# Down products of the expert passes one entry further behind their up products

**Profiler page.** How to read it: one execution, slowest core, us unless ns; L and a number is a source line. 1 busy time by engine, 2 the same in 40 slices (tenths; PEclk the granted TensorE clock), 3 DMA queues, 4 the chain that set the end, 5 groups by cost and what they waited for, 6 DMA issues and landing times.

```text
span 464.1 us, 8977 instructions
## 1 busy us (share of the span) xinstructions
PE 371.1 (80%) x2632; PEld 327.0 (70%) x2632; DVE 265.4 (57%) x732; ACT 232.3 (50%) x441; POOL 266.6 (57%) x363
## 2 busy tenths in 40 slices
PE   0798897945999989988997787977797968876692
PEld 0697585634787777658897686966686968876692
DVE  3987899734888786624654453544444545443441
ACT  1798532223567565325764463655554646463340
POOL 3769998472556555615565555545564655655454
PEclk9999999696999999999998997999998979989887
DMA  7999999931233133846655544545533434332220
GB/s 206 310 335 334 329 250 294 241 107 46 101 107 116 69 105 113 275 123 164 168 169 153 165 140 139 150 147 150 149 108 105 130 104 124 88 91 80 65 64 6
DMA packets 64286, 70.98 MB, mean 153 GB/s; under 512 B 6098, under 2 KB 59102, under 8 KB 64240
## 3 DMA queue, kind: packets, MB, share of 16 engines
q1 hardware_dynamic: 54112, 48.70, 39.5%
q0 software_dynamic: 8672, 21.19, 12.8%
q10 hardware_dynamic: 1456, 0.53, 0.5%
HBM read 28.54 MB, written 43.04 MB: 154 GB/s over the span
## 4 chain that ended last, share of the span: by engine, by line
PE 53%; issue 15%; DVE 13%; another core or an unknown queue 5%; ACT 4%; POOL 3%; DMA 2%; ACTq 2%; SPq 0%; DVEq 0%; POOLq 0%
PE psum L1639 13%; PE psum L1626 5%; PE psum L1628 5%; PE psum L1627 5%; PE psum L1616 5%; PE psum L1604 3%; PE psum L1337 2%; PE psum L1508 2%; PE psum L1446 2%; DVE hT L1274 2%; PE psum L1390 2%; PE psum L1428 1%; POOL by_lower L526 1%; DMA bias_row<-in_L_attn_gate_b 1%
## 5 line engine op out<-in xcount | busy, mean ns | idle before, releaser
L1639 PE MATMUL psum<-w_expert,hT 128*128 x560 | 84.3, 293 | 33.7 <-DVE hT L1274 26.2
L534 POOL DMA_INDIRECT by_upper<-row x70 | 68.9, 985 | 63.5 <-DVE row L1282 43.0
L548 POOL DMA_INDIRECT out<-row x70 | 68.8, 983 | 58.7 <-DVE row L1282 36.8
L1639 PEld LDWEIGHTS psum<-w_expert,hT 128*128 128x128 f32 x560 | 74.8, 205 | 38.4 <-issue 38.0
L526 POOL DMA_INDIRECT by_lower<-rows,slot_u x64 | 63.4, 990 | 51.0 <-DVE rows L952 34.1
L1626 PE MATMUL psum<-xT_high,w_now 128*128 128x256 f32 x232 | 72.6, 313 | 10.9 <-issue 10.7
L1274 DVE TENSOR_TENSOR hT<-relu,psum 128x512 f32<-128x512 f32 x58 | 39.9, 688 | 63.1 <-issue 18.6
L745 ACT ACTIVATE w_now<-w_split 128x1024 fp32r x58 | 61.3, 1059 | 19.5 <-PE psum L1628 15.5
L1628 PE MATMUL psum<-xT_high,w_now 128*128 128x256 f32 x232 | 67.7, 292 | 0.3 <-issue 0.3
L1627 PE MATMUL psum<-xT_low,w_now 128*128 128x256 f32 x232 | 67.7, 292 | 0.0
L1282 DVE SCALAR_TENSOR_TENSOR row<-psum,row 128x128 f32<-128x128 f32 x140 | 43.5, 346 | 40.1 <-PE psum L1639 22.3
(11 more groups left out here) (256 smaller groups left out, 705.4 us busy)
## 6 DMA issues: line engine op xcount, KB each, us to landing
by_lower<-blank SPq DMA_DIRECT2D x1, 10140.0 KB, 35.3
by_upper<-blank SPq DMA_DIRECT2D x1, 10062.0 KB
row<-by_lower SPq DMA_DIRECT2D x29, 260.0 KB
row<-by_upper SPq DMA_DIRECT2D x29, 258.0 KB
rows<-in_L_attn_x SPq DMA_DIRECT2D x8, 512.0 KB, 8.5
row<-by_lower SPq DMA_DIRECT2D x12, 130.0 KB
row<-by_upper SPq DMA_DIRECT2D x12, 129.0 KB
by_upper<-row POOLq DMA_INDIRECT x70
```

The source lines that it names most:

```text
L534: pool.indirect_dma_start(by_upper, bass.IndirectOffsetOnAxis(ap=row[:, q, k, SLOT_UP:SLOT_UP + 1].bitcast(U32), axis=0), row[:, q, k, 0:R ...
L548: pool.indirect_dma_start(out_rows, bass.IndirectOffsetOnAxis(ap=row[:, q, k, TOKEN:TOKEN + 1].bitcast(U32), axis=0), row[:, q, k, BASE], ...
L1639: last = pe.matmul(psum[:, 4 + n % 2, k * D:(k + 1) * D], hT[:, n % 3, f, k * P:(k + 1) * P], weights, start=(f == 0), stop=(f == FB - 1))
```

**Old kernel.**

| | before |
|---|---|
| median of 3 runs | 461.53 us (460.81 to 467.66) |
| the profiled execution | 465.88 us, its span 464.1 us |
| granted TensorE clock, mean | 0.938 |
| PE busy | 371.1 us (80%) |
| PEld busy | 327.0 us (70%) |
| DVE busy | 265.4 us (57%) |
| ACT busy | 232.3 us (50%) |
| POOL busy | 266.6 us (57%) |
| DMA | 70.98 MB, mean 153 GB/s |

**Computes.**

```python
x = layernorm(x0)                                  # x0: 8 x 1024 x 128, f32
# attention branch: linear attention with a gated key
q, k, v = split(ln(x) @ qkv_w + qkv_b); k = k * sigmoid(ln(x) @ gate_w + gate_b)
q, k = elu(q) + 1, elu(k) + 1
attn = tril(q k^T) v / (sum(q * cumsum(k)) + eps)
# expert branch: 8 experts, two per token, chosen by a Sinkhorn router
gates = sinkhorn((x @ router_w.T + router_b) / temp, 3 rounds)
g = relu(x @ wg[e]);  p = x @ wp[e];  y_e = (g * p) @ wo[e]      # wg, wp 128 x 256, wo 256 x 128
out = x0 + attn + (x + sum over the top two e of gate_e * y_e)
```

**Patch.** In the loop of a pass the down product that stood behind the up product of entry n + 2 was that of entry n + 1; it is now that of entry n. VectorE's row update moves with it. The loops run one step longer, so that the last entry still comes. ScalarE's loop has the longer range too, in which its last step does nothing.

```diff
@@ scalar
-                for i in range(-2, NE - 1):
+                for i in range(-2, NE):
@@ vector
-                for i in range(-2, NE - 1):
+                for i in range(-2, NE):
                     n = n0 + i
                     if a == 0 and i == 7:
                         divide_expert(E - 1)
                     if i + 2 < NE:
                         product(n + 2)
-                    if 0 <= i + 1 < NE:
-                        save_y(n + 1)
+                    if i >= 0:
+                        save_y(n)
                     if i + 4 < NE:
                         rest_xT(n + 4)
@@ tensor
-                for i in range(-2, NE - 1):
+                for i in range(-2, NE):
                     n = n0 + i
                     if i + 2 < NE:
                         up(n + 2)
-                    if 0 <= i + 1 < NE:
-                        down(n + 1, expert(a, i + 1))
+                    if i >= 0:
+                        down(n, expert(a, i))
                     if i + 4 < NE:
                         turn_row(n + 4)
```

**After the run.** Run time went up by 1.4%.

The changed kernel takes 472.13 us (median of 26 runs, 467.3 to 476.21). The kernel before, in as many runs beside it, takes 465.74 us (460.81 to 473.04). The ratio is 1.0142, with a 95% interval of 1.0109 to 1.0174: 1.4% slower, some 6.6 us. Some executions fall into a slower state: medians are of all runs, while ratios, intervals and the traces compared here are of fast ones alone.

The account below looks back on a forecast made before the run. From about 230 us to the end TensorE was taken to set the pace. 461.5 us minus 3 gained on waits plus 1.5 lost at the pass ends gave 460 us, 8 times in 10 between 453 and 466.

Parts of the forecast that it names:

- The wait for hT vanishes from the down product: From about 230 us on, most of TensorE's 26.2 us of waits for hT ahead of L1639 should vanish there.
- It comes back ahead of the up product, for the turned rows: The wait moves to TensorE's next up product, which needs its turned rows' low part, written by VectorE from 306.17 to 306.59.
- Ten to twelve waits give back 0.2 to 0.4 us each, 2 to 4 us in all: Up products in the passes could start slightly earlier, some 0.2 us in the wait followed; 2 to 4 us saved in all.
- the sum: Whole kernel: 461.5 us, minus 3 gained on waits, plus 1.5 lost at the pass ends, gives 460 us.
- Each pass ends with one more entry to save, 1 to 2 us in all: At the seam and kernel end, three entries' updates remain instead of two, about one 985 ns scatter later; costs 1 to 2 us.
- The slower side: GpSimd falls behind by one pair of scatters in each pass, 467 us: Rows saved later delay GpSimd some 2.6 us twice, nothing won on TensorE: 467 us; slower by over 2% had chance 0.05.
- The range, 453 to 466 us: Whole kernel: forecast 460 us, 8 times in 10 between 453 and 466; within 2% had chance 0.83.

**Why the prediction was wrong.**

The main cause of the outcome: the waits that the change was to fill are not made by the distance between up and down product, but by GpSimd's row scatters, during which TensorE's completion signals reach the other engines up to about 5 us late. Moving the down product only moves the wait, and TensorE's waits grew from 42.1 to 48.2 us. With the scatters of the second pass left out, the kernel took 431.85 us in the old order and 431.75 in the new one, against 460.34 with them, and 26 steps of its pairs took 65.93 us in both orders, against 89.8 and 90.2 with them. Why the new order loses time, and not only gains none, is seen but in part: by the traces it loses 2.9 us at the seam of the passes and 1.8 us behind the last up product, the second only where the second pass scatters (without, the two orders took 12.5 and 12.9 us there, one trace each).

- *The wait for hT vanishes from the down product.* Right: 26.2 us became none, though the down products wait 9.6 us with no releaser named (before 2.6) and 6.1 us for row updates.
- *It comes back ahead of the up product, for the turned rows.* Right: the up products of the pairs now wait 22.8 us for the low part of the turned rows.
- *Ten to twelve waits give back 0.2 to 0.4 us each, 2 to 4 us in all.* This step failed. The 3 us of the sum were read off one wait and applied to both passes, on the ground that the multiply and the turned rows' low part hang on the same finished up product. They do, but the report of that product was late, and with the down product elsewhere it was as late: in the pairs of the second pass a relu started up to 5.4 us behind the modelled end of its half of the up product before, and up to 5.3 us after. The pairs of the second pass took 95.9 us in place of 96.4, and over five kernels they don't follow the order (94.0 to 95.9 us in the new one, 94.1 and 96.4 in the old one). The first pass, up to its last up product, took 116.5 us in place of 113.6.
- *Each pass ends with one more entry to save, 1 to 2 us in all.* This step failed too, in size and in kind. From the last up product of the first pass to the first one of the second it took 11.3 us in place of 8.2, and behind the last up product of the kernel 13.2 in place of 10.8; by the means over five kernels the two are worth 2.9 and 1.8 us, against 1.5 in the sum. And it is not the added entry: with three down products at the ends of the passes alone, the ratio was 0.9999 (0.9953 to 1.0045), and with the ends put back and the body changed it was 1.0085 (1.0031 to 1.0140). At the seam the new order met the drain in the middle of a long run of scatters. GpSimd issued them until 3 us after the last up product had ended (before: 0.7 us), and the last down product waited 4.35 us. In that pause, at 327.1 us, TensorE's granted clock fell from 2.4 to 1.2 GHz for 10.2 us, so that the next two up products took 2.9 and 2.7 us where 1.7 is usual. The page "TensorE: Matmul & The Clock Gate" of the Trainium skill, section "HAM oscillation — how this bites in real kernels", describes this course, a pause followed by a cold start; the trace agrees, with that pause and a granted clock of 0.79 over the seam. That the length of the run of scatters makes the seam long is argued from these traces; no run changed it alone.
- *The slower side: GpSimd falls behind by one pair of scatters in each pass, 467 us.* The engine was the right one, the way was not, and that the time named lies near the 465.74 and 472.13 us measured is no support for it. GpSimd did not become the bottleneck by its own work; after the change it stands idle for 61 to 69 us ahead of the scatters of each pass. Its activity delays others.
- *The range, 453 to 466 us, ended too low.* The sum held two terms, a gain of 3 us and a cost of 1.5; in the traces the gain was none and the cost 4.7. So the sign was wrong too: 1.5 us faster was forecast, some 6.6 us slower measured. Another 4.2 us of the miss are no effect of the change: the kernel before, 461.53 us over the three runs known then, took 465.74 over 26.

What was overlooked stood in the trace of the kernel before. Here is one entry in it, the end of its up product, its relu and its multiply into hT (start us, duration us, engine, line, operation, in brackets the idle time before it):

```profile
300.57 0.28 PE L1628 MATMUL psum<-xT_high,w_now 128*128 128x256 f32 x1
...
303.24 0.60 ACT L764 ACTIVATE relu<-psum 128x512 f32<-128x512 f32 x1 [1.89 <-PE psum L1628]
...
304.71 0.69 DVE L1274 TENSOR_TENSOR hT<-relu,psum 128x512 f32<-128x512 f32 x1 [2.91 <-remote]
```

By its records the up product ended at about 300.9 us, and its first half at 300.1. The relu started 3.1 us behind that half, and the multiply nearly 4 us behind the whole and 0.9 us behind the end of the relu, while both engines stood idle. A consumer that starts so late with nothing else to wait for means that the signal was late, and a wait of that kind is not shortened by more distance between products.

What stays open: how the 6.6 us divide. The means of the traces give 2.9 us to the seam and 1.8 to the end. The remainder would be the first pass, which was some 3 us longer in the three kernels that had the new order there, but as long in both orders (112.6 and 112.8 us) in the two kernels without the second pass's scatters. The timed halves don't decide it: with only the first pass changed the ratio was 1.0006 (0.9947 to 1.0065), with only the second 1.0035 (0.9982 to 1.0088). Why scatters hold the signals back was not tried either.

**What to carry to other kernels.**

Before a wait is filled by moving work, compare the modelled end of the producer with the start of its consumer. Where an idle consumer starts microseconds late, the dependence is not the cause; look for what another engine does in that time, and test it by leaving that out. And a reordering that is neutral in the steady state, as in the pairs here, can still lose where a pass drains, here some 3 us at the seam and 2 at the end.

**What the runs showed of the hardware.**

While GpSimd issued indirect scatters of 128 rows back to back (0.98 us each, 0.30 us apart), the semaphore updates of TensorE came late: in the run from 392.6 us on first by some 1.7 us (at 396.90 for a down product that ended at 395.17), then by up to about 5 us, and then all at once, 76 ns apart for two groups of six matmuls, 1.0 us after the last scatter. In the 26 steps without scatters the relu followed the modelled end by 0.1 us each time in the old order. Some of SyncE's instructions were slow in the same stretches (0.70 us at 399.87 where 0.02 is usual). Of the other engines ScalarE and VectorE kept their usual durations, only their waits grew. The page "DMA: Bandwidth & Descriptors" of the Trainium skill, section "SWDGE vs HWDGE vs iDMA", says that GpSimd's transfers have their descriptors computed in software and written to rings in SBUF; no run here shows whether that is what delays the signals. Leaving out 69 of the 140 scatters of the expert passes was worth 28 us of 460, though TensorE and not GpSimd has the most work in the pairs (79.3 and 52.6 us busy of 96.4).
